# Decoder layer on one core: the gathers of the last layer spread over TensorE's chunks

### What is the reference?

```python
x = x + attention(layernorm(x))
x = x + top2_of_8_experts(layernorm(x), ctx)      # its sum is finished by gathers, see below
h = layernorm(x).reshape(-1, 128)
scores = sigmoid(h @ gate_w.T)
combine = group_limited_top8(scores + gate_bias) * scores, normalised, * 2.5   # [tokens, 32]
g = silu(einsum('th,eih->tei', h, w_gate)); u = einsum('th,eih->tei', h, w_up)
routed = einsum('tei,ehi->th', g * u * combine[:, :, None], w_down)
shared = silu(h @ sh_gate.T) * (h @ sh_up.T) @ sh_down.T
x = x + routed + shared
```

### Which lines change?

The second supertile's gathers wait for the first scores (`F["sc"]`), where two of them stood ahead of `rstd(0)` and the others right behind it. From the third supertile on, one gather is issued for each chunk, once that chunk's SiLU is done, instead of two for every other chunk with no such wait; their combines stand later. All steps of the preparation up to the routing move later by one chunk (`cmbA`, `cmbB`, `paggr` and `prstd` of the later supertiles by two). `c_ps` and `cT` stay.

```diff
--- before.py
+++ after.py
@@ -83,12 +83,12 @@
 NBG = NP2 // BG
 
 
-SLOTS = dict(cmbA=-3, cmbB=-3, paggr=-2, prstd=-2, pnb=0, pxn=1, pxT_ps=3, pxT=3, fxl=4, lg=5, lgS=5, back=6, sc=7, rt_a=8,
-             rt_b=9, rt_c=10, rt_d=11, c_ps=15, cT=15, accS=11, tp=12, x2=13)
-
-
-FIRST = dict(cmbA=4, cmbB=4, paggr=4, pnb=5, pxn=6, pxT_ps=8, pxT=8, fxl=9, lg=10, lgS=10, back=11, sc=11, rt_a=12, rt_b=13,
-             rt_c=14, rt_d=15, c_ps=18, cT=18)
+SLOTS = dict(cmbA=-1, cmbB=-1, paggr=0, prstd=0, pnb=1, pxn=2, pxT_ps=4, pxT=4, fxl=5, lg=6, lgS=6, back=7, sc=8, rt_a=9,
+             rt_b=10, rt_c=11, rt_d=12, c_ps=15, cT=15, accS=11, tp=12, x2=13)
+
+
+FIRST = dict(cmbA=5, cmbB=5, paggr=5, prstd=5, pnb=6, pxn=7, pxT_ps=9, pxT=9, fxl=10, lg=11, lgS=11, back=12, sc=12, rt_a=13,
+             rt_b=14, rt_c=15, rt_d=16, c_ps=18, cT=18)
 
 
 def steps_at(i, p):
@@ -627,10 +627,10 @@
             pool.wait_ge(s_y[0], 16 * ((NBK + 1) // 2))
             pool.wait_ge(s_y[1], 16 * (NBK // 2))
 
-            def gather(j, t):
-                if j >= 2 and t == 0:
+            def gather(j, t, part=None):
+                if j >= 2 and t == 0 and part != 1:
                     pool.wait_ge(F["cmb"], TPS + 2 * (j - 2))
-                for c in range(2):
+                for c in range(2) if part is None else (part,):
                     pool.indirect_dma_start(
                         out=yg[:, j % 2, t, c, :], out_offset=None, in_=ys,
                         in_offset=bass.IndirectOffsetOnAxis(ap=posi[:, j * TPS + t, c:c + 1], axis=0))\
@@ -657,22 +657,23 @@
 
             for t in range(TPS):
                 gather(0, t)
-            gather(1, 0)
             rstd(0)
-            for t in range(1, TPS):
+            pool.wait_ge(F["sc"], 1)
+            for t in range(TPS):
                 gather(1, t)
             for h in range(2):
                 combine(1, h)
-            rstd(1)
             for i in range(NS):
                 for p in range(NC2):
                     for name, j in steps_at(i, p):
                         if name == "prstd":
                             rstd(j)
-                    if i + 2 < NS and p % 2 == 0 and p < 8:
-                        gather(i + 2, p // 2)
-                    if i + 2 < NS and p in (8, 9):
-                        combine(i + 2, p - 8)
+                    at = p - (6 if i == 0 else 1)
+                    if i + 2 < NS and 0 <= at < 8:
+                        pool.wait_ge(F["act"], i * NC2 + p + 1)
+                        gather(i + 2, at // 2, at % 2)
+                    if i + 2 < NS and at in (8, 9):
+                        combine(i + 2, at - 8)
 
 
         @block.scalar
```

### What does the profiler show before the change?

One profiled execution on the slowest core, in us unless ns is written; L12 is line 12 of the kernel. 1 busy time (PEld: TensorE's weight loads), 2 busy tenths in 40 slices (PEclk: granted clock), 3 DMA queues, 4 the chain that ended last, 5 costly groups with the idle time before them and its releaser, 6 DMA issues. The chain is left out here.

```text
span 714.6 us, 11039 instructions
## 1 busy us (share of the span) xinstructions
PE 656.1 (92%) x3466; PEld 470.5 (66%) x3466; DVE 491.4 (69%) x1262; ACT 380.0 (53%) x699; POOL 340.7 (48%) x418
## 2 busy tenths in 40 slices
PE   8888888878789999999977899999999999999997
PEld 8555555545678888888765566666666666666663
DVE  4787788999236666666556497759586776858573
ACT  3774677653059999999723534343434434343221
POOL 6135788777756555666175656351707154000000
PEclk9998999997899999999998999999999999999999
DMA  8920130000154777763110925544535353444471
GB/s 213 327 98 1 54 89 34 30 32 37 49 146 130 219 203 212 208 181 110 59 46 19 225 56 136 145 110 119 135 105 149 96 157 104 123 119 117 108 179 28
DMA packets 74871, 84.14 MB, mean 118 GB/s; under 512 B 15345, under 2 KB 43995, under 8 KB 74814
## 3 DMA queue, kind: packets, MB, share of 16 engines
q1 hardware_dynamic: 69688, 74.93, 38.4%
q0 software_dynamic: 4288, 8.40, 4.1%
q10 hardware_dynamic: 838, 0.11, 0.1%
HBM read 64.48 MB, written 18.87 MB: 117 GB/s over the span
## 5 line engine op out<-in xcount | busy, mean ns | idle before, releaser
L905 ACT ACTIVATE r_s<-bank 128x512 f32<-128x512 f32 x136 | 80.7, 598 | 149.5 <-PE bank L1490 139.0
L1721 PE MATMUL pair_banks<-t_s,Dn 128*128 128x512 f32 x272 | 137.2, 592 | 0.6 <-DVE t_s L1324 0.6
L1316 DVE TENSOR_TENSOR rc_s<-r_s,score_banks 128x512 f32<-128x512 f32 x90 | 61.6, 685 | 60.1 <-ACT r_s L905 45.8
L1488 PE MATMUL bank<-fxh,Gh 128*128 128x512 f32 x136 | 94.6, 696 | 0.0
L1329 DVE TENSOR_TENSOR t_s<-rc_s,bcb 128x512 f32<-128x512 f32 x128 | 88.6, 694 | 1.4 <-PE pair_banks L1721 0.8
L634 POOL DMA_INDIRECT yg<-y_sorted,posi x64 | 64.1, 1002 | 30.8 <-issue 18.4
L553 POOL DMA_INDIRECT x_sorted<-xsb,posi x64 | 63.6, 994 | 26.3 <-issue 13.8
L1721 PEld LDWEIGHTS pair_banks<-t_s,Dn 128*128 128x128 f32 x272 | 51.4, 189 | 16.4 <-issue 5.3
L642 POOL TENSOR_TENSOR mvp<-mvp,meps 128x4 f32<-128x4 f32 x8 | 1.6, 202 | 111.7 <-DVE mvp L1239 111.2
L1489 PE MATMUL bank<-fxl,Gh 128*128 128x512 f32 x136 | 54.4, 400 | 0.0
L1490 PE MATMUL bank<-fxh,Gl 128*128 128x512 f32 x136 | 54.2, 399 | 0.0
(11 more groups left out here) (314 smaller groups left out, 1696.0 us busy)
## 6 DMA issues: line engine op xcount, KB each, us to landing
bcb<-c_rows SPq DMA_DIRECT2D x128, 256.0 KB
wraw<-in_L_xattn_W SPq DMA_DIRECT2D x46, 256.0 KB
x_sorted<-wraw SPq DMA_DIRECT2D x1, 5888.0 KB, 17.6
xg<-x_sorted SPq DMA_DIRECT2D x23, 256.0 KB, 3.4
y_sorted<-ysb SPq DMA_DIRECT2D x23, 256.0 KB, 2.8
ctxb<-in_ctx SPq DMA_DIRECT2D x8, 256.0 KB, 6.0
out<-x_all SPq DMA_DIRECT2D x8, 256.0 KB
x_all<-in_x SPq DMA_DIRECT2D x2, 512.0 KB, 5.3
```

The source lines that it names most:

```text
L905: act.activation(r_s[:, n % RB2, :], bank[n % 3][:, :], ACT.Silu).then_inc(F["act"], 1)
L1316: tt(rc_s[:, n % CB2, :], r_s[:, n % RB2, :], bank[3 + n % 3][:, :], ALU.mult).then_inc(F["rc"], 1)
L1488: mm(dst, wh, xh, start=start, stop=False)
L1721: mm(bank[6][:, :], Dn[:, weights_of(p), :], t_s[:, n % TB2, :], start=(p == 0), stop=(p == NC2 - 1))\
```

### What were the times without the change?

| what | value |
|---|---|
| time, median of 3 | 715.58 us |
| profiled execution: its time; its span | 716.38 us; 714.6 us |
| busy: TensorE, VectorE, ScalarE, GpSimd | 92%, 69%, 53%, 48% |
| TensorE busy, granted clock, 372 to 380 us | 1.83 of 8 us, 0.80 |
| the same, 380 to 388 us | 8.00 of 8 us, 0.77 |
| the same, 388 to 400 us | 10.97 of 12 us, 1.00 |
| the same, 400 to 440 us | 36.53 of 40 us, 0.96 |
| the same, 440 to 600 us | 156.84 of 160 us, 1.00 |
| the same, 600 to 700 us | 100.00 of 100 us, 1.00 |

### What did the forecast say?

TensorE was taken to bound the last layer. Added waits of 8.1 us, less 3.6 and about 4 if the two early gaps go, with about half of each taken, gave +3: 718.6 us, range 712.0 to 723.5.

### Did it help?

New time over old: 0.9947, so faster.

Over 23 runs of each, the kernel after takes 712.7 us (709.35 to 716.99) and the kernel before 716.8 us (713.14 to 720.81). The ratio is 0.9947, with a 95% interval of 0.9932 to 0.9962: 3.8 us faster, clear of the noise. That is inside the range that was stated (712.0 to 723.5), but to the other side of the kernel before than forecast. The profiled execution after took 715.96 us, its span is 714.2 us (714.6 before).

What follows compares the result with a forecast made beforehand.

Steps and rivals of the forecast that it cites:

- The two gaps at the start: TensorE waits at the first transposes (up to 3.6 us) and the logits' transpose (about 4 us with clock); half of each goes.
- both gaps taken as gone: Case in which both early TensorE gaps vanish: 716 us; with none gone 723.5 us.
- The first gap: First transposes end at 373.00, ScalarE takes them up at 376.63 during gathers; if gathers cause it, up to 3.6 us goes.
- Spreading the later gathers and moving their slots: Later supertiles: TensorE idles only 3.2 us in 160 (440 to 600 us), none in 600 to 700; almost nothing to win.
- The second supertile's gathers behind the first scores: Supertile 1's combine ends late, so TensorE waits for its transposes: 6.0 us idle plus 1.6 us of slow clock.
- The second gap: 2.5 us ahead of the logits' transpose during the next train; about 4 us with slow clock, and may go as well.
- the first combine of the third supertile: It ends close to its slot; an estimated 0.5 us added.

### Why was the prediction wrong?

The prediction was 718.6 us, slightly slower; measured were 712.7 us, 3.8 us faster (ratio 0.9947, 0.9932 to 0.9962).

**The main cause of the outcome.** GpSimd fetches the rows of each supertile (512 tokens) by eight indirect gathers. Where six or more of them follow one another 0.3 us apart (a train), a hand-over from TensorE to ScalarE and VectorE that falls into the train can come late, by up to 5.9 us. The lag is the time from the end of TensorE's last matmul to the start of the copy that reads its result. Of 16 hand-overs (transposes and logits of the 8 supertiles) six lagged in each of two traces of the kernel before (3.6 and 5.7 us at the first transposes, 3.8 and 5.9 us at the logits of supertile 1, 0.4 to 3.2 us at the others), and none of the 16 does with the change. Against that the change adds one wait of its own, worth 7.3 us with the slow clock behind it: the second supertile's gathers now wait for the first scores (the gate), and so its rows are ready late. With the later gathers spread (one for each chunk, behind its SiLU) and the steps of the preparation moved to later chunks (the slots), but the second supertile's gathers left where they were, the kernel takes 710.17 us (ratio 0.9905); with the gate alone it is no faster than before (1.0018). So spreading and slots carry the gain, and the gate gives some 3 us of it back (0.4 to 5.6).

**The two gaps at the start may be due to the gathers, so about half of each goes.** This step failed first. The gaps, 3.6 and 2.5 us of standstill, were rightly seen, and each was counted half, since the trace named no cause. Both stand in trains and go with them. With the second supertile's gathers held back until the transposes or the scores are through, the first lag is 0.04 us in all three kernels built so; with the train there it was 0.76, 3.63, 5.18, 5.65 and 5.90 us in the other five traces. The second is 0.06 us in the three kernels with gathers spread and slots moved, and 1.38 to 5.88 us in the five others. This alone would not have turned the forecast: both gaps taken as gone, its own sum gives 716 us, still no gain. (Half of each gives about 719.8 us by that sum; 718.6 was written, without a reason for the difference.) The rest is in the next two steps.

**The first gap is worth up to 3.6 us.** Too small by 3.4 us. The stretch up to the first chunk fell by 5.26 us, and chunks 0 to 2 by another 1.71 us. Two things were left out. The logits in the same stretch were late too, by 1.46 us. And TensorE, having stood still, had come back at a granted clock of 0.5 (378 to 382 us; 0.69 over chunks 0 to 2). The prediction added the slow clock to the second gap and to the new wait, but not to the first gap.

**Spreading the later gathers and moving their slots has almost nothing to win.** This was put at nothing and gave 2.05 us in supertiles 1 to 5. The idle time of TensorE in 440 to 600 us was 3.2 us in the trace before and is 0.3 after. The second trace of the kernel before has 6.4 us more in these supertiles than the kernel after (208.63 against 202.27 us), since the lags differ in place and size from one execution to the next. One trace is one draw; from it the prediction read a 3.2 us bound as "almost nothing", and as fixed.

**The second supertile's gathers behind the first scores cost 6.0 us of idle time and 1.6 us of slow clock.** Right, in mechanism and in size. VectorE waits for the combine with its products behind it, TensorE waits 4.49 and 1.05 us, and chunk 8 takes 8.81 us where it took 1.48, 7.3 us more against 7.6 forecast. The second gap, priced at about 4 us with its clock, gave back 2.9 us. A further 0.5 us, for the first combine of the third supertile, did not show: chunks 13 to 16 take 0.02 us less than before.

**The sum.** Less for both gaps (5.26 + 1.71 and 2.94) and for the later supertiles (2.05), more for the wait (7.33) and 0.34 us of small change: the ledger of the two traces closes at -4.29 us, and the medians say -4.1. With the second trace of the kernel before it would close at -12.05, so the ledger shows where the time went in these two executions, and the medians what the change is worth.

**What stays open.** How a train holds up the hand-over. What the traces do show is that TensorE's signal is late, and not the engine that waits for it. They hold the times of semaphore events; the views show one far from its matmul as `<-remote`. In 20 of the 21 lags the event that ScalarE waits for is recorded 0.02 to 0.03 us ahead of its start (in one none is recorded), and so up to 5.9 us behind the end of the matmul. TensorE goes on with its other matmuls meanwhile, and their signals wait as well: in the second trace of the kernel before none of TensorE's is recorded between 551.94 and 555.02 us, though four of its instructions with a signal ended there, and then five come 0.05 us apart.

The release often comes at one point: twelve lags are over 2 us, and in nine of them it came 1.35 to 2.05 us after the row of the train's last gather had ended, as 555.05 after 553.27 in that trace, or 379.71 after 378.26 with only the slots moved. That is about when the last gather's data lands (1.55 us in the kernel after, where the row of the eighth gather ends at 370.34 and VectorE, waiting for it, starts at 371.89). The Trainium skill, "Perfetto Trace Analysis", section "DMA Instruction — SWDGE (GPSIMD)", says that such a row ends when the descriptors are written and not when the data has moved; the trace agrees with it, by these 1.55 us. Other lags ended in the middle of a train (376.63, with the train going on to 378.25). Plain DMA traffic alone does not do it: in all five lags at the first transposes no packets but the gathers' own moved, and in the kernel after the transposes of supertile 1 are handed over in 0.04 us in a stretch (400 to 402 us) where the DMA engines are busy all the time with the spread of the weights. Nor is it the loading of instructions: no instruction packet moved in any of these twelve lags. Whether the writing of the descriptors or the gathers' completions are to blame was not tried. Nor is it known why the kernel with the slots alone gains 5.6 us (ratio 0.9922) with its trains still there: in the later supertiles the transposes stand one gather earlier in the train, and none of four lags.

### What carries over to other kernels?

When ScalarE and VectorE start late and together behind a matmul that had ended, look at what GpSimd issued beside it: a run of more than four indirect DMAs 0.3 us apart is a suspect, though no wait in the profile names it (it says `<-remote` or `<-issue`). Space such gathers by a wait on the work of the engine that sets the pace (and look whether that wait still holds when GpSimd is behind), or keep trains out of the few steps where one hand-over stops everything. Where such a lag can strike at random, take two traces of the same kernel before calling a gap small or a chance; and a gate that protects a hand-over should open at that hand-over and not later. Here 1.7 us of gate cost an estimated 2 us or so (ratios 0.9947 and 0.9915, intervals that overlap a little). Look as well at what a gate moves elsewhere: its own train holds up other hand-overs, and what it delays can cost as much as it saves (gate alone: 1.0018).

### What did the runs show of the hardware?

- A hand-over from TensorE takes 0.03 to 0.16 us undisturbed, and up to 5.9 us beside a train of six to eight indirect gathers; 21 of 42 hand-overs within such trains were late (none of ten at the first four gathers of a train with no other just ahead), and 0 of 46 beside single gathers or runs of up to four.
- In such a lag TensorE's signals are held back together while it goes on: none between 551.94 and 555.02 us in the second trace of the kernel before, then five 0.05 us apart.
- The last layer of the same kernel took 335.20 us in one trace and 342.96 in the other, 7.8 us more; the lags over 0.2 us add up to 12.3 us in the first and 18.5 us in the second.
- Behind a standstill of TensorE the granted clock fell to half (0.50, 1.2 of 2.4 GHz): in the kernel before from 378 to 382 us, behind a wait of 4.38 us ahead of the logits, and in the kernel after from 398 to 402 us, behind the wait of 4.49 us for VectorE's product. Shorter waits had it too: 1.35, 0.78 and 0.77 us within 3 us, and 0.50 from 386.3 to 393.1 us (in the kernel whose gate opens 1.7 us earlier). Where the first gap was gone, it stayed at 1.00 for at least 9.9 us from the start of the first chunk.
